# Attention scores in quadrants of 64 queries, and an output bias added by accumulating DMAs

## The diff under test

Attention b's scores are computed in blocks of 64 queries, each with the keys up to the block's own end: the lower 64 partitions of PSUM hold blocks 0 and 3, the upper ones blocks 1 and 2. The second query tile has its own mask, and the transposes of its probabilities are written back with the two halves of 64 swapped. VectorE writes the masked scores to SBUF, where ScalarE exponentiates them in place; the next scores wait for VectorE's extreme in place of ScalarE's exponentials. Attention a's bias is added to the residual in SBUF by two accumulating DMAs, issued by GpSimd once the layer norm has read it; each residual addition waits for them, and the bias matmuls are gone.

```diff
+HALF = P // 2
+QUERIES = ((0, 1), (3, 2))
...
+    k = np.arange(L)
+    for t, at, n in ((0, C_CAUSAL, P), (1, C_LATE, L)):
+        q = HALF * np.array(QUERIES[t])[r // HALF] + r % HALF
+        c[:, at:at + n] = np.where(k[None, :n] > q[:, None], MASKED, 0.0)
...
-            sp.dma_start(bo_r[:], bo_a).then_inc(in_a, 16)
...
+            pool.wait_ge(a_xn, NU)
+            for t in range(T):
+                nc.gpsimd.dma_start(xres[:, t * NB * D:(t + 1) * NB * D], bass.AP(bo_a.tensor, 0, [[0, P], [1, NB * D]]),
+                                    accum_op=ALU.add).then_inc(in_bo, 16)
...
 # exp_b, ScalarE
-                        c = (2 * x + hh) * 512 + t * P
-                        last = nc.scalar.activation(pb[:, o:o + (t + 1) * P], wide[:, c:c + (t + 1) * P], ACT.Exp,
-                                                    bias=nmax[:, m:m + 1], scale=-1.0, accum_out=psum[:, m:m + 1])
+                        px = pb[:, o:o + (t + 1) * P]
+                        last = nc.scalar.activation(px, px, ACT.Exp, bias=nmax[:, m:m + 1], scale=-1.0, accum_out=psum[:, m:m + 1])
...
 # out_a, TensorE
-                    nc.tensor.matmul(wide[:, o_bank(r):o_bank(r) + 512], view(cst, C_ID, [[0, P]], rows=1),
-                                     view(bo_r, 0, [[0, 4], [1, D]], rows=1), start=True, stop=False,
-                                     skip_group_check=True)
...
-                                                start=False, stop=i == len(slots) - 1,
+                                                start=k % 2 + j + i == 0, stop=i == len(slots) - 1,
...
 # scores_b, TensorE
-                need(pe, b_e, 2 * nth(n) + x - 1)
+                need(pe, b_mx, 2 * nth(n) + x - 1)
                 r = (n[1] % 2 * 2 + x) * 2 * L
                 for t in range(T):
-                    for hh in range(2):
-                        rows = slice(hh * DHB, (hh + 1) * DHB)
-                        c = (2 * x + hh) * 512 + t * P
-                        last = nc.tensor.matmul(wide[:, c:c + (t + 1) * P], qk[rows, r + t * P:r + (t + 1) * P],
-                                                qk[rows, r + L:r + L + (t + 1) * P],
-                                                start=t == 0, stop=t == T - 1, skip_group_check=True)
+                    for half, q in enumerate(QUERIES[t]):
+                        for hh in range(2):
+                            rows, n = slice(hh * DHB, (hh + 1) * DHB), (q + 1) * HALF
+                            c = (2 * x + hh) * 512 + t * P
+                            last = nc.tensor.matmul(wide[half * HALF:(half + 1) * HALF, c:c + n],
+                                                    qk[rows, r + q * HALF:r + (q + 1) * HALF],
+                                                    qk[rows, r + L:r + L + n],
+                                                    start=t == 0, stop=t == T - 1, skip_group_check=True)
...
 # turn_p, TensorE
-                        last = nc.tensor.transpose(bank[hh][:, c * P:(c + 1) * P], pb[:, o:o + P], ident)
+                        to = bank[hh][:, 0:P] if c == 0 else \
+                            view(wide, (5 + hh) * 512 + c * P + HALF, [[-HALF, 2], [1, HALF]])
+                        last = nc.tensor.transpose(to, pb[:, o:o + P], ident)
...
 # residual_a, VectorE
                 dve.wait_ge(a_y, r + 1)
+                dve.wait_ge(in_bo, T * 16)
...
 # max_b, VectorE
-                m, c, open_at = m_at(n, x) + t * 2 + hh, (2 * x + hh) * 512 + t * P, C_CAUSAL - t * P
-                s = wide[:, c:c + (t + 1) * P]
-                ins = nc.vector.tensor_tensor_reduce(out=s, in0=s, in1=cst[:, open_at:C_CAUSAL + P], scale=-1.0,
+                m, c, mask = m_at(n, x) + t * 2 + hh, (2 * x + hh) * 512 + t * P, (C_CAUSAL, C_LATE)[t]
+                o, w = p_at(n, x, hh, t), (t + 1) * P
+                ins = nc.vector.tensor_tensor_reduce(out=pb[:, o:o + w], in0=wide[:, c:c + w],
+                                                     in1=cst[:, mask:mask + w], scale=-1.0,
```

More of the change, by code:

```diff
@@ L79 @@
 SKIP = 4096.0
-C_ID, C_BEFORE, C_OPEN, C_CAUSAL, C_FIRST, C_UPTO = 0, 128, 256, 384, 512, 520
+C_ID, C_BEFORE, C_CAUSAL, C_LATE, C_FIRST, C_UPTO = 0, 128, 256, 384, 640, 648
 C_SLOT = C_UPTO + NE * NE
@@ L98, in constants @@
     c[:, C_BEFORE:C_BEFORE + P] = r[:, None] < r[None]
-    c[:, C_CAUSAL:C_CAUSAL + P] = np.where(r[None] > r[:, None], MASKED, 0.0)
+    k = np.arange(L)
+    for t, at, n in ((0, C_CAUSAL, P), (1, C_LATE, L)):
+        q = HALF * np.array(QUERIES[t])[r // HALF] + r % HALF
+        c[:, at:at + n] = np.where(k[None, :n] > q[:, None], MASKED, 0.0)
     c[:, C_FIRST:C_FIRST + NE] = NE - np.arange(NE)
@@ L181, in hybrid_layer @@
         ba = sb("ba", [P, 3])
-        bo_r = sb("bo_r", [1, D])
         sel = sb("sel", [P, 4 * HA + ROUNDS * P])
@@ L270, in hybrid_layer @@
         in_a, zeroed = sems("", "in_a zeroed")
-        in_c, = sems("", "in_c")
+        in_c, in_bo = sems("", "in_c in_bo")
         (a_ve, a_rs, a_xn, a_xT, a_xTs, a_proj, a_qkv, a_p, a_s, a_lm, a_e, a_w, a_ex, a_pv, a_sum, a_y,
@@ L571, in _ @@
             turned(0)
-            act.wait_ge(in_a, 5 * 16)
+            act.wait_ge(in_a, 4 * 16)
             act.wait_ge(zeroed, 1)
@@ L779, in _ @@
             turn_xn(1)
-            pe.wait_ge(in_a, 5 * 16)
+            pe.wait_ge(in_a, 4 * 16)
             for u in range(NU):
@@ L1525 @@
         "b_a": np.stack([a["attn_a_b" + i] for i in "qkv"], axis=1),
-        "bo_a": a["attn_a_bo"][None],
+        "bo_a": np.tile(a["attn_a_bo"], NB)[None],
         "w_b": np.concatenate([a["attn_b_W_" + i].reshape(HB * DHB, D).T for i in "QKV"], axis=1),
```

## What the kernel has to compute

```python
# attention a
scores = jnp.where(mask, raw, 0.0) / scale
out = jnp.einsum('bhlm,bmhd->blhd', softmax(scores), v).reshape(Bx, Lx, Dx)
return out @ Wo.T + bo
# attention b
scores = jnp.einsum('biph,biqh->biqp', K, Q)
mask = jnp.tril(jnp.ones((q_len, q_len), dtype=bool))
scores = jnp.where(mask[None, None, :, :], scores, NEG_INF)
attn = jax.nn.softmax(scores / np.sqrt(d_head), axis=-1)
z = jnp.einsum('biph,biqp->biqh', V, attn)
```

## Where the time went without the edit

| | |
|---|---|
| time, median of 3 runs | 532.01 us (531.11 to 533.39) |
| the profiled execution | 533.75 us, its span 532.0 us |
| PE busy | 444.2 us, 84% of the span |
| DVE, ACT, POOL busy | 377.9, 246.4, 237.4 us |
| 192 to 440 us (attention b): PE, DVE, ACT, POOL busy | 243.50, 196.00, 160.61, 113.27 of 248.00 us, granted clock 1.00 |
| 60 to 85 us (attention a's output): PE, DVE busy | 23.67, 20.01 of 25.00 us, granted clock 1.00 |
| 20 to 60 us: DMA share | 1.01 |
| waits of PE and its weight loads on POOL at L991, 192 to 440 us | 2.3 and 8.9 us |

### One profiled run, no edit

One profiled execution on the slowest core, in us unless ns is written; L12 is line 12 of the kernel. 1 busy time (PEld: TensorE's weight loads), 2 busy tenths in 40 slices (PEclk: granted clock), 3 DMA queues, 4 the chain that ended last, 5 costly groups with the idle time before them and its releaser, 6 DMA issues.

```text
span 532.0 us, 10637 instructions
## 1 busy us (share of the span) xinstructions
PE 444.2 (84%) x3378; PEld 345.7 (65%) x3378; DVE 377.9 (71%) x1466; ACT 246.4 (46%) x867; POOL 237.4 (45%) x248
## 2 busy tenths in 40 slices
PE   2947897623999389999999999999999999539993
PEld 1324555522999256787777777777777687429992
DVE  6699987933666359857769688696888878446662
ACT  1631000501554036757747577476774847205550
POOL 6000987562444324534436335473354536513453
PEclk9988999555999789999999999999999999959997
DMA  8999900024664300000000000000000000136650
GB/s 314 401 423 421 377 2 1 29 93 119 210 180 133 88 2 2 0 1 2 1 1 3 1 1 12 10 21 2 2 11 12 20 1 22 41 96 198 178 156 6
DMA packets 21944, 47.80 MB, mean 90 GB/s; under 512 B 3297, under 2 KB 13544, under 8 KB 19458
## 3 DMA queue, kind: packets, MB, share of 16 engines
q1 hardware_dynamic: 18882, 40.80, 22.0%
q0 software_dynamic: 3008, 6.34, 3.5%
HBM read 23.88 MB, written 24.15 MB: 90 GB/s over the span
## 4 chain that ended last, share of the span: by engine, by line
PE 65%; DVE 11%; issue 8%; POOL 8%; DMA 3%; ACT 3%; POOLq 0%; SPq 0%; DVEq 0%
PE ps L920 9%; PE ps L864 8%; PE ps L877 7%; PE ps L991 7%; PE ps L961 7%; PE ps L1004 7%; PE ps L927 4%; PE ps L937 4%; POOL sorted_in L482 3%; POOL vT L512 3%; PE ps L751 2%; PE ps L709 2%; PE ps L772 2%; DVE prod L1102 2%; ACT vT L649 1%
## 5 line engine op out<-in xcount | busy, mean ns | idle before, releaser
L512 POOL TENSOR_TENSOR vT<-vT,prec 128x256 f32<-128x256 f32 (+1 forms) x128 | 103.2, 827 | 135.8 <-DVE prec L1435 135.3
L649 ACT ACTIVATE vT<-ps,nmax 128x128 f32<-128x128 f32 (+1 forms) x256 | 104.9, 437 | 13.4 <-DVE nmax L1426 11.7
L1426 DVE CUSTOM_DVE_ANT_0 ps<-ps,cst 128x128 f32<-128x128 f32 (+1 forms) x256 | 84.6, 383 | 10.2 <-PE ps L961 9.8
L658 ACT COPY prod<-ps 128x384 f32<-128x384 f32 x96 | 43.1, 483 | 74.2 <-PE ps L991 74.2
L920 PE MATMUL ps<-xnT,wb 128*128 128x256 f32 x256 | 67.4, 386 | 1.4 <-DVE qk L1408 0.9
L991 PEld LDWEIGHTS ps<-cst,vT 128*128 128x128 f32 x384 | 42.9, 141 | 31.0 <-issue 20.9
L991 PE MATMUL ps<-cst,vT 128*128 128x128 f32 x384 | 54.5, 278 | 3.2 <-POOL vT L512 3.2
L649 ACT ACTIVATION_READ_ACCUMULATOR vT<-ps,nmax 128x1 f32 x256 | 56.6, 221 | 0.0
L961 PE MATMUL ps<-qk 64*128 64x128 f32 (+1 forms) x512 | 51.3, 338 | 1.3 <-ACT vT L649 1.3
L1408 DVE COPY qk<-ps 128x512 f32<-128x512 f32 x64 | 43.4, 678 | 11.2 <-PE ps L920 11.2
L877 PE MATMUL ps<-w2s,pv 128*128 (+1 forms) x368 | 49.4, 277 | 1.0 <-ACT pv L622 0.5
(11 more groups left out here) (151 smaller groups left out, 806.9 us busy)
## 6 DMA issues: line engine op xcount, KB each, us to landing
sorted_in<-zero SPq DMA_DIRECT2D x1, 16512.0 KB, 58.7
pv<-in_w SPq DMA_DIRECT2D x30, 259.0 KB
pv<-sorted_in SPq DMA_DIRECT2D x46, 129.0 KB
wps<-in_w SPq DMA_DIRECT2D x1, 2072.0 KB, 8.7
w2s<-in_w SPq DMA_DIRECT2D x1, 2048.0 KB, 13.1
wb<-in_w_b SPq DMA_DIRECT2D x1, 1536.0 KB, 17.5
xres<-in_x SPq DMA_DIRECT2D x4, 256.0 KB, 4.0
b2s<-in_b SPq DMA_DIRECT2D x1, 512.0 KB, 14.4
```

The costliest lines, as they stand in the source:

```text
L512: last = nc.gpsimd.tensor_tensor(px, px, view(prec, m_at(n, x) + t * 2, [[1, 2], [0, (t + 1) * P]]), ALU.mult)
L649: last = nc.scalar.activation(pb[:, o:o + (t + 1) * P], wide[:, c:c + (t + 1) * P], ACT.Exp, bias=nmax[:, m:m + 1], scale=-1.0, accum_out= ...
L658: nc.scalar.copy(pT[:, c:c + BLOCKS * P], bank[hh][:, 0:BLOCKS * P]).then_inc(b_pa, 1)
L1426: ins = nc.vector.tensor_tensor_reduce(out=s, in0=s, in1=cst[:, open_at:C_CAUSAL + P], scale=-1.0, scalar=-MASKED * 2, op0=ALU.add, op1=AL ...
```

## A guess before measuring

The prediction took attention b to be bound by TensorE, busy 243.50 of 248.00 us. From 532.0 us it took 5.9 for the scores, after waits, and 3.1 for attention a's bias: 523 us, range 516 to 531.

## Timing with the edit

Change in run time: -1.4%.

The changed kernel takes 524.91 us (median of 4 runs, 524.42 to 526.45) beside 531.86 us (531.11 to 533.39) before. The ratio is 0.9861, 95% interval [0.9835, 0.9888]: about 7.4 us less, where the two medians lie 6.95 us apart. The profiled execution is the one of 524.73 us, its span 522.9 us.

What follows compares the result with a forecast made beforehand.

Steps and rivals of the forecast that it cites:

- A microsecond saved on TensorE in attention b is one saved: Attention b, 192 to 440 us: TensorE's savings arrive in full while the chain over VectorE, ScalarE and GpSimd keeps its slack.
- waits of about 11 us: Attention b, transposes of the probabilities: what the chain over VectorE, ScalarE and GpSimd was said to cost already.
- Four tiles overlap, so 1.28 us a step: Attention b's scores: 32 records on four tiles take 1.15 to 1.44 us a step, likeliest 1.28, saving 7.4 us.
- 1.5 us given back in waits: Attention b: 1.5 us taken off the scores' gain for waits on the divided probabilities, showing once scores are shorter.
- The slower way: Attention b's scores: unequal small matmuls block each other, 60 ns a record, 1.92 us a step, 542 us; slower given 0.11.
- "Three of four" bias matmuls on the path: Attention a: bias matmuls take 1.12 us four times; removing the three on the path saves about 3 us.
- have some 35 us to land: Attention a's accumulating DMAs: time to land before the first residual at 67.6 us, so nothing was counted for them.

## Afterwards

### Why the prediction was right in its outcome, and which step was off

The forecast was 523 us with 516 to 531 as the range; the kernel took 524.91 us. The main cause of the gain is the time that TensorE spends on attention b's scores: 1.25 us a step in place of 1.51, in a stretch (24 of attention b's 32 steps) where TensorE was busy 200.57 of 202.20 us. With attention b's change alone the kernel took 524.8 us beside 532.17 (ratio 0.9882, 6.3 us less), and with everything of it but the quadrants 532.45 us (ratio 1.0007). The bias by DMAs alone gave 1.1 us (ratio 0.9979). The two ratios multiply to 0.9861, the measured one; that they meet to four digits is chance, as they are known to 0.004 and 0.002.

- **A microsecond saved on TensorE in attention b is one saved, as long as the other engines' chain keeps its slack.** Right for the most part. In the 24 steps TensorE's busy time fell by 5.94 us and the stretch by 5.0. The prediction drew it from a chain of waits that it had read for 33 us only. Over all of attention b (192 to 440 us) the chain also held GpSimd's division (4.2%) and ScalarE's exponentials (2.7%). Its "waits of about 11 us" that the other engines already cost are a misreading: TensorE's matmuls waited 2.3 us there for GpSimd and sat idle 4.5 us in all; the other 8.9 us are waits of weight loads, which run beside matmuls.
- **Four tiles overlap, so 1.28 us a step.** Right, and slightly cautious: 1.25 us. The evidence was attention a's scores, on four column groups of TensorE. The Trainium skill says in "TensorE: Matmul & The Clock Gate", Part 3: Packing small matmuls, that matmuls on tiles of different row and column groups run concurrently. The traces agree: 32 records of 160 columns on average take 1.25 us, 39 ns each on four tiles, where 16 records of 192 columns on average took 94 ns each on two. The gain splits in two. With quadrants but all keys of the tile the scores took 1.46 us a step and the kernel 1.8 us less than before (ratio 0.9966); the key columns left out bring the other 0.21 us a step.
- **1.5 us given back in waits.** Right in kind, somewhat too small: 32 steps of 0.26 us are 8.3 us, and by the kernel's time 6.3 us arrived (4.1 to 8.4), so 2.0 us were lost. The traces place most of it. The 24 steps passed on 5.0 of 6.2 us: TensorE's idle time rose by 0.94 us there, at the transposes that wait for GpSimd's division and behind copies by VectorE. The four steps before them passed on 0.72 of 1.04 us and the last two 0.1 of 0.5. What the first two passed on can't be told: the same code takes 16.35 and 17.61 us from the first projection to the first product with the values, as TensorE's granted clock starts at 0.50 and rises at another moment in each execution.
- **The slower way, small matmuls blocking each other at 60 ns a record.** It didn't happen: a record took 39 ns.
- **"Three of four" bias matmuls on the path, about 3 us.** This is the step that failed. Three stood in the chain of waits, 1.05 us each, but taking them out paid for two only, and the bias by DMAs alone made the kernel 1.1 us faster (0.2 to 2.0). VectorE's wait behind two of them shrank by 1.05 us each, from 1.42 to 0.37 and from 2.23 to 1.18 us. The last matmul had slack, because VectorE was at the next layer norm. The first one had been followed by a wait of VectorE too (1.13 us), and that wait is gone; but behind it stood a product of VectorE that ended 1.34 to 1.35 us after a sum of GpSimd's in both kernels. Started 1.05 us earlier beside that sum, 0.40 us after it in place of 1.46, the product took 3.29 us in place of 2.24. The rows, before:

```profile
61.28 2.35 POOL L456 TENSOR_TENSOR sum<-pv 128x1024 f32<-128x1024 f32 x1
61.43 0.29 DVE L1130 SCALAR_TENSOR_TENSOR zall<-ex,ps 128x128 f32<-128x128 f32 x1 [1.13 <-PE ps L734]
...
62.74 2.24 DVE L1134 TENSOR_TENSOR ex<-ex,zinv 128x1280 f32<-128x1280 f32 x1
```

and after:

```profile
61.57 2.35 POOL L464 TENSOR_TENSOR sum<-pv 128x1024 f32<-128x1024 f32 x1
...
61.97 3.29 DVE L1142 TENSOR_TENSOR ex<-ex,zinv 128x1280 f32<-128x1280 f32 x1
```

With the bias by DMAs alone and the sum held back until the product was done, the product took 1.49 us (the kernel 530.43 us beside 532.13, ratio 0.9961). A copy of 16 columns in front of the next layer norm also got longer beside GpSimd, 1.45 us in place of 1.08. The Trainium skill states in "SBUF — State Buffer", Who interferes with whom, that VectorE and GpSimd share a pair of SBUF ports under an exclusive lock, which an operation of VectorE with two SBUF inputs also needs against a GpSimd operation that reads SBUF. The traces agree: the product took 1.49 us alone, and beside the sum it ended 1.34 to 1.35 us after the sum's end, in all seven kernels in which the two overlap.
- **Nothing for the DMAs, which "have some 35 us to land".** They had more, and nothing contradicts the step. GpSimd issues them from 14.7 to 16.7 us and they land in 13.8 us at the median; they are needed some 50 us after they were issued, at the first residual addition at 67.9 us. With the bias left out altogether attention a's last residual addition starts at 90.02 us, with the DMAs at 89.82 and 89.45 us. By the times the ratio was 0.9967 [0.9949, 0.9985] without the bias, beside 0.9979 [0.9962, 0.9997] with the DMAs, which leaves a cost of up to about 2 us elsewhere open.

The sizes that missed, about 0.5 us too little loss in attention b and about 2 us too much gain in attention a, are together more than the miss of the median, 1.9 us; the scores, a little faster than forecast, paid back about 1 us. So the forecast came this close partly because its misses went both ways.

### What to carry to other kernels

Where the chain of waits holds one engine only, price a change by that engine's records in such steps, and expect a part of it back as waits: here 24 steps in the middle of attention b passed on 5.0 of 6.2 us, and the last two, where the pipeline drains, 0.1 of 0.5. Read the chain over the whole stage, and tell waits of weight loads from idle time of the matmuls. Cutting causal scores into quadrants pays by the columns that each tile of TensorE no longer streams, 320 in place of 384 here. The order of blocks 0, 1 and 3, 2 gives every tile the same sum of columns; what another order would cost, no run here shows. Before counting a wait as gained, look at what the waiting engine does next: if that operation's end is tied to another engine's, the earlier start buys nothing.

### What the runs showed of the hardware

- Doubling the records of attention b's scores (16 to 32 a step, from 64 x 128 to 64 x 64 tiles) for the same products made them 0.05 us shorter, 1.46 in place of 1.51 us.
- VectorE's masked maximum over 256 columns took 418 ns when it wrote to SBUF and 455 ns when it wrote to PSUM, and reading its accumulator behind it took 83 in place of 141 ns. ScalarE's exponential took 498 ns from SBUF and 491 ns from PSUM, and reading its accumulator behind it took 192 in place of 222 ns.
- Operations of VectorE on four columns, 0.16 us as a rule, took 1.27 us beside a GpSimd sum over 1,024 columns and 1.08 us beside one over 512, and each ended within 0.03 us of the sum's end.
- At attention b's first projection the granted clock was 0.50 (1.2 GHz), after TensorE had sat idle for over 8 us; it rose to 1.00 (2.4 GHz) at another moment in two executions of the same code, and the stretch up to the first product with the values took 17.61 and 16.35 us.
